# Gradient stage in steps of four row blocks, with planar columns and the magnitude in PSUM

## The diff under test

A step now has four row blocks of one lane: 16 full units of 4 lanes, 2 units that pair the last two row blocks of two groups, and one step for the last rows, 73 steps in all. The stencil of a step is done in two halves, each of the old size, between which each unit's ghost columns are made; the tile shapes stay 128x128 and 64x64. The two channels lie one after the other instead of interleaved, so a moving row of the stencil is 128 columns at an offset of 0, 1 or 2 elements of 2 bytes. The ghost columns are made once per unit from x1 (x with y added) after its last lane and no longer from x before its first, so y has 256 columns a block and not 260, and VectorE copies them. High and low parts of g lie on the two halves of the partitions of one tile. All 32 channels of g are made before the first step. The root is written to PSUM, where VectorE reads it. The lag of the stencil behind y is 5 steps of the new size (before: 2 of the old), and x has 5 slots in SBUF and not 4.

```diff
 UP = W // PH
 UG = UP + 2
 SPAN = UG * GROUP
-RB = 2
 VALID = ROWS - 4
 BLOCKS = (H - 8) // VALID
-TILES = BLOCKS // RB
 STRIP = 8
 STRIP0 = H - STRIP
 CG = 2
 CH = C // CG
 HG = GROUPS // CG
-UNITS = TILES * CG
-UNIT = HG * RB * SPAN
 PACK = ROWS // STRIP
-SG = GROUPS // (RB * PACK)
-XSLOTS = 4
+XSLOTS = 5
 SIDE = P // 2
+SUBS = 4
+LANES = 4
+QUARTERS = GROUPS // LANES
+TILES = BLOCKS // SUBS
+FULL = QUARTERS * TILES
+LAST = BLOCKS - TILES * SUBS
+PAIR = SUBS // LAST
+PAIRED = GROUPS // (LANES * PAIR)
+UNITS = FULL + PAIRED
+UNIT = LANES * SUBS * SPAN
+HALF = SUBS // 2
...
-        t["xb"] = sb("xb", [P, XSLOTS, HG, RB, SPAN])
-        t["ew_hi"], t["ew_lo"] = sb("ew_hi", [P, PH * UG], F32R), sb("ew_lo", [P, PH * UG], F32R)
-        t["eh"] = sb("eh_t", [P, (BLOCKS + PACK) * ROWS], F16)
+        t["xb"] = sb("xb", [P, XSLOTS, LANES, SUBS, GROUP, UG])
+        t["ew_hi"], t["ew_lo"] = sb("ew_hi", [P, W], F32R), sb("ew_lo", [P, W], F32R)
+        t["eh"] = sb("eh_t", [P, 2 * (BLOCKS + PACK) * ROWS], F16)
...
-        self.unit, self.lane = divmod(number, HG)
+        self.unit, self.lane = divmod(number, LANES)
         self.strip = self.unit == UNITS
-        self.tile, half = divmod(self.unit, CG)
-        self.g = half * HG + self.lane
         self.slot, self.two, self.three = self.unit % XSLOTS, number % 2, number % 3
+        self.top = False
+        if self.strip:
+            self.pieces = [(slice(k, k + 1), None) for k in range(SUBS)]
+            self.blocks = [BLOCKS + j for j in range(PACK)]
+        elif self.unit >= FULL:
+            first = ((self.unit - FULL) * LANES + self.lane) * PAIR
+            self.pieces = [(slice(k * LAST, (k + 1) * LAST), first + k) for k in range(PAIR)]
+            self.of = [(first + k // LAST, TILES * SUBS + k % LAST) for k in range(SUBS)]
+        else:
+            quarter, tile = divmod(self.unit, TILES)
+            g = quarter * LANES + self.lane
+            self.top = tile == 0
+            self.pieces = [(slice(0, SUBS), g)]
+            self.of = [(g, tile * SUBS + k) for k in range(SUBS)]
+    def terms(self, k):
+        return [(k * PACK + j, BLOCKS + j) for j in range(PACK)] if self.strip else [self.of[k]]
...
-    LAG_HI, LAG_LO, LAG_GRAD, LAG_SQ, LAG_MAG, LAG_OUT = 1, 1, 2, 3, 5, 6
+    LAG_HI, LAG_GRAD, LAG_MAG = 4, 5, 7
+    LAG_SQ = (LAG_GRAD, LAG_GRAD + 1)
     PARTS = 3
-    HALF_G = 2 * UG
-    EARLY = CH + 4
+    HALF_COLS = HALF * GROUP * UP
     xb, ew_hi, ew_lo, eh_t, hmat, ghost_t = (t[n] for n in ("xb", "ew_hi", "ew_lo", "eh", "hmat", "ghost"))
-    steps = [Step(n) for n in range(UNITS * HG + SG)]
+    steps = [Step(n) for n in range(UNITS * LANES + 1)]
     with ExitStack() as gr:
-        g_parts = [sb(f"g_{part}", [P, GROUPS, 2, HALF_G, GROUP], F16, at=gr) for part in ("hi", "lo")]
...
+        gt = sb("gt", [P, C, PH, UP], F16, at=gr)
+        phi, plo = (sb(n, [P, PARTS, SUBS, GROUP, UG], F16, at=gr) for n in ("phi", "plo"))
+        sq = [sb(f"sq{half}", [P, 2, HALF_COLS], at=gr) for half in range(2)]
+        ssum = sb("ssum", [P, 2, 2 * HALF_COLS], at=gr)
+        yps = ps("yps", [P, 2, 512], gr)
+        gps = [ps(f"gps{half}", [P, 2, 512], gr) for half in range(2)]
         mps = ps("mps", [P, 2, 512], gr)
-        banks = [mps, yps, gps[0], gps[1]]
+        banks = [b[:, i] for b in (yps, gps[0], gps[1], mps) for i in range(2)]
         x_out = [sem(f"x_out{i}") for i in range(XSLOTS)]
-        cleared, ghost_ps, ghosts = sem("cleared"), sem("ghost_ps"), sem("ghosts")
+        ghost_ps, ghosts = sem("ghost_ps"), sem("ghosts")
         y_done, x1_done, hi_done, lo_done = sem("y_done"), sem("x1_done"), sem("x1_hi"), sem("x1_lo")
         grad_done, sq_done, sum_done = sem("grad_done"), sem("sq_done"), sem("sum_done")
         mag_done, out_done = sem("mag_done"), sem("out_done")
         g_ps, g_hi_done, g_done = sem("g_ps"), sem("g_hi_done"), sem("g_done")
-        def g_bank(c):
...
+        def of_channel(c):
+            return gt[:, c].rearrange("p e u -> p (e u)")
+        def inner(s, subs):
+            return xb[:, s.slot, s.lane, subs, :, 1:1 + UP].rearrange("p b c u -> p (b c) u")
+        def in_psum(bank, subs):
+            return bank[:].rearrange("p h (v u) -> p (h v) u", u=UP)[:, subs.start * GROUP:subs.stop * GROUP]
+        def scale_of(name, s, subs, g):
+            return t[f"strip_{name}"][:, subs.start:subs.stop] if s.strip else t[name][:, g:g + 1]
...
-                for two in range(2):
-                    nc.gpsimd.memset(mag[:, two, 0, UP * GROUP:], 0.0).then_inc(cleared, 1)
+                def sums(s, half):
+                    pool.wait_ge(sq_done, 2 * s.number + half + 1)
+                    need(pool, mag_done, s.number - 1)
+                    nc.gpsimd.tensor_tensor(ssum[:, s.two, half * HALF_COLS:(half + 1) * HALF_COLS],
+                                            sq[half][:, 0], sq[half][:, 1], ALU.add).then_inc(sum_done, 1)
                 for s in steps:
-                    pool.wait_ge(sq_done, s.number + 1)
-                    need(pool, mag_done, s.number - 1)
-                    nc.gpsimd.tensor_tensor(ssum[:, s.two], sq[:, s.two, 0], sq[:, s.two, 1], ALU.add).then_inc(sum_done, 1)
+                    for half in range(2):
+                        sums(s, half)
             @block.tensor
             def _(pe):
                 def make_g(c):
-                    if c < EARLY:
...
+                    need(pe, g_done, c - len(banks) + 1)
                     for table in (ew_lo, ew_hi):
-                        for half in range(2):
-                            last = T.matmul(g_bank(c)[:, half, 0:HALF_G], t["modes"][:, c].rearrange("r w v m -> r (w v m)"),
-                                            table[:, half * HALF_G:(half + 1) * HALF_G], start=table is ew_lo, stop=table is ew_hi)
+                        last = T.matmul(banks[c % len(banks)], t["modes"][:, c].rearrange("r w v m -> r (w v m)"),
+                                        table[:], start=table is ew_lo, stop=table is ew_hi)
                     last.then_inc(g_ps, 1)
-                def ghost_columns(unit):
...
+                def ghost_columns(s):
+                    pe.wait_ge(x1_done, s.number + 1)
+                    lanes = lanes_of(s.unit)
                     for half, column in enumerate((1, UP)):
                         rows = slice(half * SIDE, (half + 1) * SIDE)
-                        edge = xb[rows, s.slot, 0:lanes, :, column * GROUP:(column + 1) * GROUP]
+                        edge = xb[rows, s.slot, 0:lanes, :, :, column].rearrange("p l b c -> p (l b c)")
                         for o in range(2):
                             at = (1 - half) * SIDE + o * ROWS
-                            last = T.matmul(mps[at:at + ROWS, 1, HALF_G:HALF_G + lanes * RB * GROUP], ghost_t[rows, o * ROWS:(o + 1) * ROWS],
-                                            edge.rearrange("p g r c -> p (g r) c"), start=True, stop=True)
+                            last = T.matmul(yps[at:at + ROWS, 0, 0:lanes * SUBS * GROUP], ghost_t[rows, o * ROWS:(o + 1) * ROWS],
+                                            edge, start=True, stop=True)
                             last.then_inc(ghost_ps, 1)
                 def y(s):
                     need(pe, x1_done, s.number)
-                    pe.wait_ge(g_done, C if s.unit >= CG else (s.g + 1) * GROUP)
...
+                    if s.lane == 0:
+                        need(pe, ghosts, s.unit)
+                    for k in range(SUBS):
+                        at = slice(k % HALF * GROUP * UP, (k % HALF + 1) * GROUP * UP)
+                        terms = [(part, g, block) for part in range(2) for g, block in s.terms(k)]
+                        for i, (part, g, block) in enumerate(terms):
+                            eh_at = (part * (BLOCKS + PACK) + block) * ROWS
+                            for e in range(PH):
+                                last = T.matmul(yps[e * ROWS:(e + 1) * ROWS, k // HALF, at], eh_t[:, eh_at:eh_at + ROWS],
+                                                gt[:, g * GROUP:(g + 1) * GROUP, e], start=i == 0, stop=i == len(terms) - 1)
                     last.then_inc(y_done, 1)
-                def stencil(s, part, d, near, rows, cols, **flags):
-                    kinds = [(slice(r, r + 1), r) for r in range(RB)] if s.tile == 0 and not s.strip else [
-                        (slice(0, RB), 2 if s.strip else 1)]
+                def stencil(s, half, part, d, near, rows, cols, kinds, **flags):
                     u = 1 if not near else 2 if rows.start == 0 else 0
-                    for blocks, v in kinds:
...
+                    for subs, v in kinds:
+                        src = part[rows, s.three, half * HALF + subs.start:half * HALF + subs.stop, :, u:u + UP]
+                        last = T.matmul(gps[half][cols, d, subs.start * GROUP * UP:subs.stop * GROUP * UP],
```

(155 more changed lines are left out.)

134 lines of the change are left out of this document (28 added, 106 removed).

## What the kernel has to compute

```python
x = x + irfft2(pad(einsum(rfft2(gn(x))[:, :32, :32, :], W)))     # 8 x 512 x 512 x 32, f32
z = gn(x)                                      # 16 groups of 2 channels
p = avg_pool3_same(z)
x = x + sqrt(sobel_x(p)**2 + sobel_y(p)**2 + 1e-6)
```

## The kernel as it stood

| | before |
|---|---|
| median of 3 runs | 602.84 us (602.4 to 603.06) |
| profiled execution, slowest core | span 601.6 us |
| spans of the cores | 591.9 to 601.6 us |
| TensorE matmul busy | 519.0 us (86%) |
| VectorE busy | 459.1 us (76%) |
| ScalarE busy | 388.3 us (65%) |
| GpSimd busy | 245.8 us (41%) |
| chain that ended last | PE 63%, of it the stencil 47% and y 14% of the span |

### One profiled run, no edit

The page is one execution under the profiler, slowest core; times in us unless marked ns, Lnnn a source line. Parts: engine busy times, 40 slices in busy tenths (PEclk is TensorE's granted clock), DMA queues, the critical chain, the costliest instruction groups (busy, mean ns, idle before and its releaser), DMA issues.

```text
span 601.6 us, 13138 instructions; the slowest of 8 cores (591.9 to 601.6 us)
## 1 busy us (share of the span) xinstructions
PE 519.0 (86%) x5220; PEld 232.4 (39%) x5220; DVE 459.1 (76%) x682; ACT 388.3 (65%) x562; POOL 245.8 (41%) x165
## 2 busy tenths in 40 slices
PE   0487698996619899999999999999999999999980
PEld 0122232334418567634334434343343434344340
DVE  0656576673368568998988898889889988998882
ACT  0001112114329489899888988898899889888971
POOL 1300000000000145666666666666676667666741
PEclk9878788787657799999999999999999999999996
DMA  8999999951970000576756575767666766664236
GB/s 208 309 290 321 316 324 288 316 187 55 316 288 1 1 2 1 136 236 211 228 142 226 192 221 154 227 196 209 172 209 202 196 195 199 213 162 118 59 76 160
DMA packets 15917, 113.74 MB, mean 189 GB/s; under 512 B 2032, under 2 KB 2416, under 8 KB 11280
## 3 DMA queue, kind: packets, MB, share of 16 engines
q1 hardware_dynamic: 15504, 112.24, 61.9%
q0 software_dynamic: 352, 0.66, 0.3%
HBM read 78.68 MB, written 34.21 MB: 188 GB/s over the span
## 4 chain that ended last, share of the span: by engine, by line
PE 63%; DVE 3%; ACT 1%; issue 1%; POOLq 0%; POOL 0%; DVEq 0%; ACTq 0%
PE gps L832 47%; PE yps L820 14%; DVE g_lo L978 2%; PE mps L785 2%; ACT g_hi L913 1%; PE mps L803 1%; ACT sq L900 0%; DVE xb L968 0%; POOLq L733 0%; ACT mag L908 0%; DVE plo L958 0%; POOL ssum L768 0%; DVE xb L945 0%; DVE xb L972 0%; DVEq L733 0%
## 5 line engine op out<-in xcount | busy, mean ns | idle before, releaser
L768 POOL TENSOR_TENSOR ssum<-sq 128x512 f32<-128x512 f32 x146 | 238.5, 1633 | 169.7 <-ACT sq L900 169.5
L832 PE MATMUL gps<-phi,hmat 64*64 64x512 f16 (+3 forms) x972 | 203.0, 365 | 2.0 <-ACT sq L900 1.4
L832 PE MATMUL gps<-plo,hmat 64*64 64x512 f16 (+3 forms) x972 | 197.7, 355 | 0.0
L900 ACT ACTIVATE sq<-gps 128x1024 f32<-128x1024 f32 x146 | 146.7, 1005 | 0.0
L941 DVE SCALAR_TENSOR_TENSOR xb<-yps,y_unscale,xb 128x520 f32<-128x520 f32 x144 | 108.7, 755 | 37.2 <-PE yps L820 35.1
L908 ACT ACTIVATE mag<-ssum,eps_t 128x512 f32<-128x512 f32 x146 | 105.0, 719 | 39.9 <-DVE xb L968 35.3
L968 DVE SCALAR_TENSOR_TENSOR xb<-xb,mean,mag 128x516 f32<-128x516 f32 x144 | 128.5, 893 | 0.5 <-ACT mag L908 0.5
L395 DVE BATCH_NORM_STATS2 bn<-xb 128x6 f32<-128x512 f32 x128 | 77.4, 678 | 53.3 <-DMA xb<-x_rows 53.3
L954 DVE SCALAR_TENSOR_TENSOR plo<-xb,lift,phi 128x520 f16<-128x520 f32 x144 | 116.7, 810 | 0.0
L348 PE MATMUL zps<-xb,fh_t 128*64 128x512 f32 x256 | 76.9, 752 | 38.5 <-DMA xb<-x_rows 31.4
L890 ACT ACTIVATE phi<-xb,lift 128x520 f16<-128x520 f32 x144 | 103.2, 716 | 0.0
(11 more groups left out here) (119 smaller groups left out, 231.3 us busy)
## 6 DMA issues: line engine op xcount, KB each, us to landing
xb<-x_tiles SPq DMA_DIRECT2D x18, 2080.0 KB, 8.5
xb<-x_rows SPq DMA_DIRECT2D x16, 2048.0 KB, 23.5
out_units<-xb SPq DMA_DIRECT2D x72, 455.0 KB
wt_t<-w_dram SPq DMA_DIRECT2D x2, 2048.0 KB, 25.8
hm_raw<-hm_dram SPq DMA_DIRECT2D x1, 768.0 KB, 6.1
xb<-x_strip SPq DMA_DIRECT2D x1, 520.0 KB, 3.6
out_strip<-xb SPq DMA_DIRECT2D x1, 520.0 KB
ew_raw<-ew_dram SPq DMA_DIRECT2D x1, 260.0 KB, 4.4
```

The lines of the kernel that those rows point to most:

```text
L768: nc.gpsimd.tensor_tensor(ssum[:, s.two], sq[:, s.two, 0], sq[:, s.two, 1], ALU.add).then_inc(sum_done, 1)
L832: last = T.matmul(gps[s.two][cols, d].rearrange("p (r v) -> p r v", r=RB)[:, blocks], hmat[rows, v, d, near, cols], part[rows, s.three, bl ...
L900: A.activation(sq[:, s.two], gps[s.two][:], ACT.Square).then_inc(sq_done, 1)
```

## A guess before measuring

TensorE was taken to set the pace: 3 us of waits, 9.5 us of steady steps and 1.5 us of drain saved, 9 us lost in the fill, so 5 us faster, 598 us, range 590 to 606 us.

## Timing with the edit

Change in run time: +0.54%.

The changed kernel takes 606.48 us (median of 7 runs, 605.65 to 609.78) against 603.06 us for the kernel before on the same chip: a ratio of 1.0054 with a 95% interval of 1.003 to 1.0078. It is slower by about 3.4 us, where 5 us faster was forecast. Some executions of either kernel fall into a slower state, with the cores of one die over 1% longer at a lower granted clock; ratios and their intervals leave these executions out, the medians of times keep them.

A forecast was written before the change was run, and what follows sets the result against it.

The forecast's parts named there:

- TensorE sets the pace, and smaller VectorE and ScalarE work pays almost nothing: Steady steps: VectorE waits 37.2 us for y, so halving VectorE's and ScalarE's operations pays almost nothing by itself.
- 9.5 us saved in the steady steps: TensorE's steady steps: tile-shape change 0.11 us, narrower y 0.02 us; 0.13 us a step, 73 times: 9.5 us saved.
- 3 us of small waits saved: TensorE: fewer operations on VectorE and ScalarE remove small waits that a crowded VectorE causes, about 3 us saved.
- All g first changes nothing: 12 late tables of g, 0.68 us each, cost as much ahead of the steps: 8 us moved, nothing changed.
- The fill costs 9 us more: First y to first stencil: six y's, five awaited additions, 15 to 20 us, 6 real work; some 9 us more lost.
- The drain loses 1.5 us less: Drain, at the end of the pipeline: should lose about 1.5 us less than before.
- a way to the other side: Half-clocked fill costing 20 us or more, stencil's moving rows 2% longer: near 609 us; chance of slower overall 0.20.

## Looking back

### Why the prediction was wrong

The main cause of the outcome: filling the pipeline costs 10.7 us more than before, more than the 8.0 us that the steady steps save. In the changed kernel 19.5 us pass from the first y to the first stencil, with six y's in them of 0.99 us each at full clock, 5.9 us of real work: 13.6 us lost. Before, 5.9 us passed with 3.0 us of work (three y's of 0.56 us, two tables of g of 0.68 us): 2.9 us lost. The loss has two parts that depend on each other. The waits on the one y buffer: with the first four y's in four buffers that stretch fell from 19.5 to 12.8 us, while the granted clock rose too, from 0.50 to 0.66. And the half clock: the granted clock is 0.50 there, a y takes 1.90 us and not 1.06 us, and with TensorE kept busy by useless matmuls the stretch fell by 5.1 us and the stencils behind it by 1.8 us, of which 2.9 us were given back ahead of the first y. How many us belong to the waits alone is not shown. The half clock itself is not new, since the kernel before was granted 0.50 in its fill too; its stretch was short. That the time can be had back is shown by a third run: with only 8 of the 32 channels of g made ahead and the other 24 put between the y's of the fill, the kernel took 600.55 us, 0.9836 of the kernel before on that chip (0.978 to 0.9893), and its way from the first g to the end was 7.0 us shorter than the changed kernel's, which ran on another chip.

Step by step:

- **TensorE sets the pace, and smaller VectorE and ScalarE work pays almost nothing: right.** VectorE's busy time fell by 53 us, ScalarE's by 40 us, GpSimd's by 53 us, and VectorE's wait for y rose from 37.2 to 92.4 us.
- **9.5 us saved in the steady steps (one change of tile shape less, narrower y): right in kind, 1.5 us too much.** A step takes 4.91 us where two old ones took 5.02: 0.11 us and not 0.13, 8.0 us in all. The y's saved the 0.13 us that were forecast, 0.99 us for two old ones of 0.56 us; the two stencil halves, counted as unchanged, gave 0.02 us back. No run took the change of tile shape and the narrower y apart.
- **3 us of small waits saved: wrong as a net term.** The stretch from the first stencil to the last matmul fell by 19.4 us. Of it 8.0 us are the above, 4.2 us are y's that now lie ahead of it (5.9 less 1.7), 6.8 us are ten tables of g at 0.68 us that left it. That leaves 0.4 us. There was less to save than 3 us, and part of it was given back. In steady steps of the kernel before y took 0.574 us in the mean up to the stencil and 0.56 us in the median: small waits of 1.4 us over the 102 steps read from 260 to 550 us, and none in the changed kernel. TensorE's waits for the squares in the drain went from 1.4 us to 1.1 us. Against that, the first stencil half at half clock took 3.7 us and not 1.96 us, where the first stencil before took 2.6 us and not 1.95 us, about 1 us more lost; and a step with ghost columns takes 0.24 us more than one without and not 0.20 us, 0.7 us over the units.
- **All g first changes nothing: right.** The kernel before with that part alone came to 421.9 us from the first g to the end, against 421.5 us. In the changed kernel, 7.2 us more ahead of the first y, two tables less in the fill and ten less between the steps give 7.2 - 1.4 - 6.8 = -1.0 us.
- **The fill costs 9 us more: the step was seen, and undersized by 1.7 us.** A y and its addition took 3.3 us a turn, above the 3.0 us that had been allowed at most (y 1.0 to 1.7 us, addition 1.3 us; y took 1.9 us), so the stretch was 19.5 us and not the 17.5 us used. That it still lies in the forecast's 15 to 20 us is in part luck: six y's and five additions at the prices given add up to 12.5 to 16.7 us, with the ghost columns, 1.1 us in the trace, to 13.6 to 17.8 us and not to 15 to 20 us.
- **The drain loses 1.5 us less: wrong, and by the most, 3.4 us.** From the last matmul to the end took 18.3 us and not 16.4 us. The prediction gave no reason for its 1.5 us and had nothing on what follows TensorE's last matmul. The last full unit is done 3.9 us behind that matmul (before: 2.0 us), and only then are its four stores and the strip's issued. 1.2 us of this is ScalarE's order: with the last root ahead of the last squares the end came at 17.1 us. The other 0.7 us goes with a wait that vanished and paid nothing: before, TensorE's very last stencil waited 1.4 us for the squares, which put the last matmul later beside the last unit's result. Counted from the last stencil matmul of the full units, their last result came after 7.3 us before, 8.4 us in the changed kernel and 7.2 us with the order turned round, so ScalarE's order accounts for the whole growth.

The terms close: 10.7 + 1.9 - 8.0 - 0.4 - 1.0 = +3.2 us, where the medians differ by 3.4 us. The forecast was -5 us; the 8.2 us between are 1.7 (fill), 3.4 (end), 2.6 (small waits) and 1.5 (steady steps), less 1.0 (g). No single term turned the sign. It was a difference of two numbers near 10 us, each with an error near 2 us, with the end left out, and a range of 590 to 606 us was too narrow for that.

The prediction named a way to the other side, which would end near 609 us: a long fill at half clock that costs 20 us or more, and moving rows of the stencil that take 2% longer at offsets of 2 bytes. The first is what happened, at 19.5 us. The second cost little: the stencil's 64x64 matmuls take 388 and 376 ns in the mean in steady steps, as before (388 and 375), and the 128x128 ones 387 and 382 ns (383 and 378), 1% longer. A stencil half takes 0.01 us longer, 1.5 us over all 146; whether the offsets are the reason, no run shows.

The clock's part agrees with the Trainium skill, "TensorE: Matmul & The Clock Gate", Part 1: "the default state is throttled, and activity releases the throttle." This trace shows it with 0.50 granted while TensorE alternated 1.9 us of y with 1.4 us of waiting, and 1.00 from 231 us on, after the stencils had begun at 225.9 us and TensorE no longer waited.

### What to carry to other kernels

Steps of twice the size with a lag of five and not two put 5.9 us of y ahead of the first stencil where 1.7 us were, and waits and a low clock made 19.5 us of it, so set the fill and the drain, in full steps and at the clock that a trace shows for such a stretch, against the saving per step times the number of steps. Work that has been moved ahead of the loop belongs into the fill if the first steps don't need it: here 24 of 32 tables took 16.0 us off ahead of the first y and put 9.2 us into the fill. And read the end from the last result to be stored: in a fixed order of operations on ScalarE, the operation that a store waits for should not stand behind one that only the very last piece needs.

### What the runs showed of the hardware

- VectorE and GpSimd slowed each other where VectorE read two operands from SBUF. In the kernel before, VectorE's addition of the magnitude did so and took 743 to 1843 ns for 516 elements, 893 ns in the mean; with the magnitude in PSUM 1024 elements never took over 1279 ns, and GpSimd's sum of 512 elements went from 1633 to 1274 ns in the mean. No run moved the root alone, but one trace shows the same by itself: in the kernel before, from 330 to 550 us, VectorE's low part of x (two operands from SBUF, 520 elements) took 0.74 us without GpSimd's sum beside it and 1.00 us in the mean with over 0.3 us of overlap, while the addition of y (one operand in PSUM) took 0.75 and 0.76 us. The Trainium skill, "GPSIMD Engine Reference", section 8, has GpSimd sharing its SBUF interfaces with VectorE, with contention for instructions of two SBUF inputs; these numbers agree.
- VectorE's addition of y takes 755 ns for 520 elements and 1284 ns for 1024: 1.05 ns for each further element, and by an estimate from these two some 0.2 us for each operation that doesn't depend on its size.
- In the changed kernel TensorE was granted a clock of 1.00 in the stretch from 300 to 550 us on all eight cores at once, while it was busy without a break.
